# Routing half of the last layer's tokens inside the attention, with the two softmaxes combined by a ratio

## What was changed

The last layer gets groups of 8 tiles, and its first four groups (32 tiles, batches 0 to 3) are routed in the attention's loop, two batches behind it. Rows are normalised by ScalarE into one copy for each tile; it is scattered for the first choice, its two extra columns are rewritten, and it is scattered for the second. The transposes, logits and ranks use the PSUM bank of the product with V. The constants of the layers are made once and kept, and the roots of the variances are taken by GpSimd at the attention's pace.

The two maps are no longer both scaled by their sums: the second is multiplied by a ratio of the two sums and added to the first, and the remaining factor, one number per row, is applied by ScalarE to the output of the mixing product. The copy of V out of PSUM goes behind the scan, and the buffer of the incoming rows is single instead of double.

```diff
-    M = Moe(T, D, E, F)
+    first = Moe(T, D, E, F, [16] + [8] * (TILES // 8 - 2), 3)
+    last = Moe(T, D, E, F, [8] * (TILES // 8), 4)
...
 def moe_phase(...):
-            for g in range(M.EARLY):
+            for g in range(M.EARLY if first else 0):
...
 # in attention_phase
-        def dve_coef(dve, n):
+        def dve_ratio(dve, n):
             dve.wait_ge(ex_done[0], n + 1)
             dve.wait_ge(ex_done[1], n + 1)
-            nc.vector.reciprocal(rec[:, :], esum[:, n % 3, :]).then_inc(rec_done, 1)
+            k = n % 3
+            if n >= 2:
+                dve.wait_ge(pc_done, n - 1)
+            nc.vector.reciprocal(rec[:, n % 2, :], esum[:, k, :]).then_inc(rec_done, 1)
             dve.wait_ge(rec_done, n + 1)
-            dve.wait_ge(pl_done, n // TT + 1)
-            nc.vector.tensor_tensor(coef[:, n % 3, :], rec[:, :], pl[:, n // TT % 2, :], ALU.mult).then_inc(coef_done, 1)
-
-        def act_scale(act, n):
-            act.wait_ge(coef_done, n + 1)
-            nc.scalar.activation(Ex[:, n % 3, 0, :], Ex[:, n % 3, 0, :], ACT.Copy,
-                                 scale=coef[:, n % 3, 0:1]).then_inc(sc_done, 1)
+            nc.vector.scalar_tensor_tensor(out=ratio[:, k:k + 1], in0=esum[:, k, 0:1], scalar=nslam[:, 0:1],
+                                           in1=rec[:, n % 2, 1:2], op0=ALU.mult, op1=ALU.mult).then_inc(ratio_done, 1)
 
         def dve_pc(dve, n):
-            dve.wait_ge(sc_done, n + 1)
-            dve.wait_ge(coef_done, n + 1)
-            nc.vector.scalar_tensor_tensor(out=Ex[:, n % 3, 1, :], in0=Ex[:, n % 3, 1, :], scalar=coef[:, n % 3, 1:2],
-                                           in1=Ex[:, n % 3, 0, :], op0=ALU.mult, op1=ALU.add).then_inc(pc_done, 1)
...
+            nc.vector.tensor_tensor(coef[:, n % TT:n % TT + 1], pl[:, b % 2:b % 2 + 1], rec[:, n % 2, 0:1], ALU.mult)
+            dve.wait_ge(ratio_done, n + 1)
+            nc.vector.scalar_tensor_tensor(out=Ex[:, k, 1, :], in0=Ex[:, k, 1, :], scalar=ratio[:, k:k + 1],
+                                           in1=Ex[:, k, 0, :], op0=ALU.mult, op1=ALU.add).then_inc(pc_done, 1)
...
         # pe_mix
-                nc.tensor.matmul(out, xnT[:, b % 3, k], A["mixB"][:, :], start=False, stop=False)
-                i = nc.tensor.matmul(out, CT[:, pair % 2, tile_cols(j)], A["Wc"][:, :], start=False, stop=True)
+                nc.tensor.matmul(out, xnT[:, b % 3, k], A["mixB"][:, :], start=False, stop=True)
+                i = nc.tensor.matmul(psM[:, tile_cols(2 + j)], CT[:, pair % 2, tile_cols(j)], A["Wc"][:, :], start=True, stop=True)
...
+        def act_oc(act, pair):
...
+            for j in (0, 1):
+                t = 2 * p + j
+                i = nc.scalar.activation(O[:, q, t, :], psM[:, tile_cols(2 + j)], ACT.Copy, scale=coef[:, t:t + 1])
+            i.then_inc(oc_done, 1)
 
         def dve_o(dve, pair):
...
-            nc.vector.tensor_copy(O[:, q, 2 * p:2 * p + 2, :].rearrange("p t d -> p (t d)"), psM[:, 0:2 * P]).then_inc(o_done, 1)
+            nc.vector.tensor_tensor(both, both, psM[:, 0:2 * P], ALU.add).then_inc(o_done, 1)
...
+        NORM, TURN, LOGITS, EXP, TOP, RANKS, FIRST, SECOND, TABLE = 2, 3, 7, 8, 12, 15, 16, 19, 20
+        def routed(n):
+            for g in range(M.EARLY):
+                u = n - 2 * TT - TT * g
+                if 0 <= u <= TABLE + 2:
+                    yield g, u
+        def act_fnorm(act, g, c):
...
+            for t in range(4 * c, 4 * c + 4):
+                i = nc.scalar.activation(fxn[:, fslot(g) + t, 0:D], X[:, g * TT + t, :], ACT.Identity,
+                                         scale=frstd[:, g * TT + t:g * TT + t + 1], bias=fnmr[:, t:t + 1])
+            i.then_inc(fnorm_done, 1)
...
+        def dve_frow1(dve, g):
+            rows = fxn[:, fslot(g):fslot(g) + TT, :]
+            dve.wait_ge(RT.scattered[g], 16 * TT)
+            nc.vector.tensor_copy(rows[:, :, D + 1], const["ids"][:, 1, g * TT:g * TT + TT])
+            nc.vector.tensor_copy(rows[:, :, D], RT.share[:, 1, 0:TT]).then_inc(frow1_done, 1)
...
+        def psC_free(pe, n):
+            for g, u in routed(n):
+                if u in (TURN, TURN + 2):
+                    pe.wait_ge(fT_done, 2 * g + (u - TURN) // 2 + 1)
+                if u == LOGITS:
+                    pe.wait_ge(flogits_done, g + 1)
+                if u == RANKS:
+                    pe.wait_ge(RT.ranks_used, g + 1)
...
+        def dve_routing(dve, n):
+            late = sorted(routed(n), reverse=True)
+            for g, u in late:
+                if u == LOGITS:
+                    dve_flogits(dve, g)
+            for g, u in late:
+                if u == RANKS:
+                    RT.dve_route(dve, g, 5)
+                    RT.dve_route(dve, g, 6)
+                if u == LOGITS:
+                    RT.dve_route(dve, g, 0)
+                if u == TOP:
+                    RT.dve_route(dve, g, 1)
+                    RT.dve_route(dve, g, 2)
+                if u == TOP + 1:
+                    RT.dve_route(dve, g, 3)
+                if u == TOP + 2:
+                    dve_frow0(dve, g)
+                if u == SECOND - 1:
+                    dve_frow1(dve, g)
+                if TABLE <= u <= TABLE + 2 and has_table(g):
+                    RT.dve_table(dve, g, u - TABLE)
+        def pool_routing(pool, n):
+            for g, u in routed(n):
+                if u in (FIRST, FIRST + 1):
+                    pool_fscatter(pool, g, 0, u - FIRST)
+                if u in (SECOND, SECOND + 1):
+                    pool_fscatter(pool, g, 1, u - SECOND)
...
         # PE's loop
                 if t % 2 == 0 and n >= 2:
+                    psC_free(pe, n - 1)
                     pe_pv(pe, n // 2 - 1)
+                pe_routing(pe, n)
...
         # ACT's loop
-                if n + 1 < NT:
-                    act_scale(act, n + 1)
                 act_pt(act, n)
                 if n + 2 < NT:
                     act_ex(act, n + 2, 0)
+                if t % 2 == 1 and n >= 3:
+                    act_oc(act, (n - 3) // 2)
+                if n + 2 < NT:
                     act_ex(act, n + 2, 1)
+                act_routing(act, n)
...
                 if t % 2 == 1 and n >= 3:
                     act_sq(act, (n - 3) // 2)
+                act_rows(act, n)
...
         # DVE's loop
                 if n + 1 < NT:
-                    dve_coef(dve, n + 1)
+                    dve_ratio(dve, n + 1)
...
+                dve_routing(dve, n)
```

More of the change, by code:

```diff
@@ L49, in __init__ @@
         self.NB = self.quota[-1]
-        self.EARLY = 3
+        self.EARLY = early
         self.RING = 24
+        self.LONGEST = max(self.quota[g] - self.first_block(g) for g in range(len(sizes)))
         self.chunk0 = [at // 4 for at, _ in self.groups]
@@ L67, in moe_phase @@
+def moe_phase(nc, tag, persist, M, R, ins, first, aw=None):
     T, D, E, F, FS = M.T, M.D, M.E, M.F, M.FS
@@ L93, in moe_phase @@
+        wr, tri_r, ones_r, one, desc, jt, ecap, ids, spare = (const[k] for k in (
+            "wr", "tri_r", "ones_r", "one", "desc", "jt", "ecap", "ids", "spare"))
+        restarts = const["restarts"]
+        if first:
+            tri = sb("tri", [P, P])
+            jti, capi = sb("jti", [1, NB], I32), sb("capi", [P, E], I32)
+            idsi, sparei = sb("idsi", [P, 2, TILES], I32), sb("sparei", [P, NC], I32)
         blank = sb("blank", [P, NC, ROW])
-        spare, sparei = sb("spare", [P, NC]), sb("sparei", [P, NC], I32)
@@ L105, in moe_phase @@
[L105 to L110, removed]
+        lg, ex, mask, share, sidx = R.lg, R.ex, R.mask, R.share, R.sidx
@@ L135, in moe_phase @@
         logits_ready, logits_done = sem("logits_ready"), sem("logits_done")
[L136 to L140, removed]
+        rows_done, padded = sem("rows_done"), sem("padded")
         xs_in = [sem(f"xs_in{k}") for k in range(3)]
@@ L149, in moe_phase @@
         out_done = sem("out_done")
+        G0 = 0 if first else M.EARLY
+        K0 = M.chunk0[G0]
         def ring(t):
@@ L179, in pe_normT @@
         def pe_normT(pe, g, c, early):
-            k, t0 = M.chunk0[g] + c, M.groups[g][0] + 4 * c
+            k, t0 = M.chunk0[g] + c - K0, M.groups[g][0] + 4 * c
             pe.wait_ge(norm_done, k + 1)
@@ L193, in pe_logits @@
         def pe_logits(pe, g, c, early):
-            k = M.chunk0[g] + c
-            if k == 0:
+            k = M.chunk0[g] + c - K0
+            if first and k == 0:
                 pe.wait_ge(wr_in, 16)
@@ L343, in act_root @@
             nc.scalar.activation(r0[:, at:at + n], v0[:, at:at + n], ACT.Sqrt).then_inc(root, 1)
-        parts = [(0, 16), (16, 16), (32, 16), (48, 16)] if first else [(0, TILES)]
+        parts = [(0, 16), (16, 16), (32, 16), (48, 16)]
         split_at = [(0, 1), (2, 3), (4, 5), (6, 7), (), ()]
@@ L368, in dve_norm @@
                 last = max(j for j in range(G) if M.groups[j][0] < t0 + n_of(g) - M.RING)
-                dve.wait_ge(scattered[last], 16 * 2 * n_of(last))
```

(217 more changed lines are left out.)

443 lines of the change are left out of this document (248 added, 195 removed).

## What the kernel has to compute

```python
x = x + 0.5 * ffn(layernorm(x))      # 8 experts, top 2 by softmax score, hidden width 512
x = x + attn(layernorm(x))
x = x + 0.5 * ffn(layernorm(x))      # the "last layer"
# inside attn, per sequence (b):
a1 = softmax(q1 @ k1.T * sc); a2 = softmax(q2 @ k2.T * sc)
ctx = (a1 - slr_lam * a2) @ v
mixed = ssm_out + (p_medium + p_full) * (ctx @ slr_wo)
out = concat([mixed, xn]) @ mix_w
out = residual + rms(out, w_norm_out)    # and a small "bus" term per sequence
# inside ffn, per token:
scores = softmax(xt @ Wr.T); the two best experts, with shares score / (sum of the two)
out = sum over the two of share * Wd_e @ (relu(Wg_e @ xt) * (Wu_e @ xt))
```

## Where the time went without the edit

| | before |
|---|---|
| median time | 1731.4 us |
| profiled execution | 1735.52 us, its span 1733.8 us |
| PE, VectorE, ScalarE, GpSimd busy | 78%, 66%, 56%, 42% of the span |
| attention, roughly | 563 to 1165 us of the span |
| first and last expert matmul of the last layer | 1272 us, about 1676 us |
| PE, VectorE, ScalarE busy from 800 to 1000 us | 171.75, 147.85, 132.39 of 200 us |

### Its profile

The page is one execution under the profiler, slowest core; times in us unless marked ns, Lnnn a source line. Parts: engine busy times, 40 slices in busy tenths (PEclk is TensorE's granted clock), DMA queues, the critical chain, the costliest instruction groups (busy, mean ns, idle before and its releaser), DMA issues. The chain is left out here.

```text
span 1733.8 us, 22323 instructions
## 1 busy us (share of the span) xinstructions
PE 1344.7 (78%) x6294; PEld 1028.5 (59%) x6294; DVE 1151.3 (66%) x2930; ACT 971.7 (56%) x1971; POOL 721.9 (42%) x694
## 2 busy tenths in 40 slices
PE   2169999899990688888888888873169999899960
PEld 2157777777760456666666666653157777677750
DVE  7858878566652567878767777856368788566632
ACT  3236666666762557768567585731036666566740
POOL 1765777544444111222212120012756777444444
PEclk9999999999995678989878888885579999999995
DMA  9766667767633000000000000000266666766628
GB/s 306 284 212 202 218 206 230 249 210 243 220 114 106 0 25 25 1 25 25 1 1 1 1 1 1 1 1 16 83 214 208 219 213 223 251 209 237 214 76 281
DMA packets 80746, 232.04 MB, mean 134 GB/s; under 512 B 15792, under 2 KB 33008, under 8 KB 69616
## 3 DMA queue, kind: packets, MB, share of 16 engines
q1 hardware_dynamic: 62448, 193.10, 33.7%
q0 software_dynamic: 18176, 37.52, 6.0%
HBM read 171.51 MB, written 59.06 MB: 133 GB/s over the span
## 5 line engine op out<-in xcount | busy, mean ns | idle before, releaser
L563 POOL DMA_INDIRECT ytok<-ffn_ysb,ffn_rowid x312 | 317.0, 1016 | 315.9 <-ACT ffn_ysb L310 244.5
L508 DVE TENSOR_TENSOR ffn_hl<-ffn_h,ffn_hh 128x512 fp32r<-128x512 f32 x312 | 215.9, 692 | 164.7 <-ACT ffn_hh L296 162.6
L296 ACT ACTIVATE ffn_hh<-ffn_h 128x512 fp32r<-128x512 f32 x312 | 197.2, 632 | 226.6 <-DVE ffn_h L503 225.6
L557 POOL DMA_INDIRECT xsort<-ffn_xnd,ffn_sidx x256 | 262.2, 1024 | 137.4 <-issue 77.4
L503 DVE TENSOR_TENSOR ffn_h<-ffn_rg,ffn_psU 128x512 f32<-128x512 f32 x312 | 212.9, 682 | 72.2 <-PE ffn_psU L174 56.6
L289 ACT ACTIVATE ffn_rg<-ffn_psG 128x512 f32<-128x512 f32 x312 | 184.4, 591 | 74.8 <-PE ffn_psG L174 74.1
L1286 DVE TENSOR_REDUCE at_nmax<-at_psE 128x1 f32<-128x1024 f32 x128 | 150.3, 1215 | 6.7 <-PE at_psE L1280 6.3
L1307 ACT ACTIVATE at_Ex<-at_Ex,at_coef 128x1024 f32<-128x1024 f32 x64 | 73.5, 1148 | 136.1 <-DVE at_coef L1303 135.3
L1294 ACT ACTIVATE at_Ex<-at_psE,at_nmax 128x1024 f32<-128x1024 f32 x128 | 140.9, 1110 | 2.9 <-DVE at_nmax L1286 2.9
L172 PE MATMUL ffn_psG<-ffn_xsh,ffn_W 128*128 128x512 f32 x312 | 140.5, 450 | 0.0
L244 PE MATMUL ffn_psY<-ffn_hh,ffn_W 128*128 128x512 f32 x312 | 129.4, 415 | 13.7 <-ACT ffn_yTs L302 13.4
(11 more groups left out here) (255 smaller groups left out, 2816.5 us busy)
## 6 DMA issues: line engine op xcount, KB each, us to landing
ffn_W<-wsplit SPq DMA_DIRECT2D x78, 1024.0 KB, 5.2
ffn_W<-wsplit SPq DMA_DIRECT2D x78, 512.0 KB, 4.1
ffn_xs<-xsort SPq DMA_DIRECT2D x78, 260.0 KB, 3.6
wsplit<-ffn_W SPq DMA_DIRECT2D x8, 1536.0 KB, 7.6
at_yy<-ytok SPq DMA_DIRECT2D x16, 512.0 KB, 4.6
ffn_ysb<-ytok SPq DMA_DIRECT2D x16, 512.0 KB, 5.8
ffn_ysb<-in_weights SPq DMA_DIRECT2D x8, 768.0 KB, 8.4
ytok<-ffn_ysb,ffn_rowid POOLq DMA_INDIRECT x312, 4.2
```

What stands on the lines that cost most here:

```text
L296: nc.scalar.activation(hh[:, i % 2, f, :], h[:, n % 2, :], ACT.Copy).then_inc(hh_done, 1)
L508: nc.vector.tensor_tensor(hl[:, i % 2, f, :], h[:, n % 2, :], hh[:, i % 2, f, :].bitcast(F32), ALU.subtract).then_inc(hl_done, 1)
L557: pool.indirect_dma_start(xsort, bass.IndirectOffsetOnAxis(ap=sidx[:, t, r:r + 1], axis=0), xnd[:, ring(t), r, :], None).then_inc(scattere ...
L563: pool.indirect_dma_start(ytok, bass.IndirectOffsetOnAxis(ap=rowid[:, i, c:c + 1], axis=0), ysb[:, i % YR, c, :], None).then_inc(sent[i % ...
```

## Expected

The prediction took GpSimd's scatters to set the start-up's end and a loop of nearly full VectorE, ScalarE and TensorE to bound the attention. Its sum was 1731.4 - 87 - 37 - 14 + 43 + 8 = 1644 us, range 1612 to 1680.

## Timing with the edit

The kernel now needs 1.5% less time.

The kernel after takes 1706.93 us in the median of four runs (1701.55 to 1707.87) against 1731.97 us for the kernel before, measured beside it: a ratio of 0.985 (95% interval 0.9833 to 0.9868), 25.0 us faster. The profiled execution of the kernel after is its fastest, 1701.55 us with a span of 1699.8 us; that of the kernel before, at 1735.52 us, lies above its median. The two spans therefore differ by 34.0 us, 9 us more than the medians.

The account below looks back on a forecast made before the run.

Parts of the forecast that it names:

- The start-up loses about 87 us: Last layer's start-up: of 95.3 us to the first expert matmul an estimated 8 us stays, about 87 us go.
- The scaling pass that leaves ScalarE is worth 37 us: Attention: without ScalarE's 1.149 us pass a tile, counted fully on even tiles only, 32 x 1.15 = 37 us off.
- nearly full: Attention: VectorE, ScalarE and TensorE hand each tile around in a loop, each claimed to have little idle time.
- Taking V over after the scan is worth 14 us: Attention: a shorter VectorE wait, perhaps 2 us in each of seven batches, 14 us off.
- The routing exposes 43 us of VectorE and 8 us of ScalarE: Attention: 43 of 54 us of small VectorE steps and 8 of 16 us of ScalarE's normalised tiles add time.
- The attention comes out even, within some 30 us: Attention: gains of 37 and 14 us against added costs of 43 and 8 us, claimed to balance within some 30 us.
- The strongest way to the other side: Attention: routing exposed (54 + 16 us), TensorE bank waits (40 us), no scaling gain: 110 against 87, 1754 us; slower given 0.04.

## Afterwards

### Why the prediction was wrong

The prediction was 1644 us with a range of 1612 to 1680 us; the kernel after takes 1706.93 us. The direction was right, but 25 us came off instead of 87.

**The main cause.** The change moved four groups' routing from a stretch in which it was the only work into a loop that is largely paced by VectorE's fixed order, and there it cost back more than half of what the start-up gave. The two gains that were to pay for this, 37 us from a pass taken off ScalarE and 14 us from a copy that VectorE does later, were next to nothing. The last layer's start-up, from its first instruction to its first expert matmul, fell from 95.3 to 10.8 us. The attention's loop rose from 548.9 to 594.4 us, all of it in the batches that carry routing.

Two parts of the 45.5 us can be told apart. One is small VectorE steps, of the routing and of the new ratio, held up by GpSimd: with nothing changed but the start of GpSimd's large additions, so that they run beside VectorE's maxima, the loop took 579.8 us and the kernel 1690.61 us. That is 14.6 us of the loop. The other 30.9 us (579.8 less 548.9) remain with 39.1 us of plain routing steps on VectorE, four fifths of them. Two measurements support that share. With some of these steps repeated, 14.5 us more of VectorE, the loop rose by 13.2 us and the kernel by 10.9 us. And the last two of the eight batches, with 19.2 us of routing on VectorE and 0.4 us on TensorE, take 128.1 us instead of 113.2. What the routing's matmuls (13.6 us of TensorE in the loop), its scatters on GpSimd and TensorE's mean granted clock (0.82 over the loop, 0.84 before) have in the 30.9 us was not tried apart.

**The start-up loses about 87 us.** Right: 84.5 us. The block load, weights, transposes and split were put at 8 us and took 10.8 us, the load alone 5.53 us where the forecast had 2.73.

**The scaling pass that leaves ScalarE is worth 37 us.** This is the step that failed. The kernel before with the combination by a ratio alone took 1733.70 us, a ratio of 1.0007 (0.9983 to 1.0031): worth nothing. Beside the routing it is worth some 6 us by the medians: with the scaling pass put back the kernel after took 1713.02 us. The rows of the kernel before said so: ScalarE stood idle for 88.9 us ahead of 40 such passes, waiting for VectorE, and VectorE's combination, which needs the scaled map, stood idle for 0.0 us. The pass of 1.149 us ran beside two maxima of 1.215 us each that VectorE does in between, so no engine had waited for it. With the ratio alone ScalarE waited elsewhere, 92.7 us ahead of the copy of the transposed map and 17.9 us ahead of the exponentials. The prediction took "nearly full" from busy shares (ScalarE 66% from 800 to 1000 us) and priced the relief by the instruction's duration.

**Taking V over after the scan is worth 14 us.** The copy of V out of PSUM was to shorten a wait of VectorE. Wrong in the same way. With the copy put back ahead of the scan the kernel took 1707.10 us. The wait that it shortened (26.6 us over five batches in the kernel before) stood at VectorE, but TensorE's next preparing step also waits for that copy, and the time came back one tile later.

**The routing exposes 43 us of VectorE and 8 us of ScalarE.** The sum of 51 us is near the 45.5 us measured, but by luck, as its parts are not. ScalarE's share is nothing that can be seen: with each of its row tiles normalised twice the kernel took 1702.02 us. VectorE's 54 us were counted from plain steps; in the kernel after they were 55.5 us, of which 16.4 us went when GpSimd's additions started later: some 39.1 us of plain steps, and a hold by GpSimd that the prediction had not seen. Four steps of the new ratio were held too.

**The attention comes out even, within some 30 us.** Its loop came out 45.5 us longer, because the two gains of 51 us on paper were none, while the routing's price was real.

**What the sum left out.** Between the last combination and the start of the last layer 7.5 us were added. About 2 us are the roots of the last two batches, which GpSimd now takes behind the last statistics (they end 2.1 us after VectorE's last step). The rest is a wait between the two phases: 6.6 us from the last instruction of the attention to the first of the last layer, where the kernel before had 1.1 us. The trace shows what fills it: the drain, the instruction that closes the attention on GpSimd, lasts 7.01 us and ends 5.3 us after GpSimd's last root. All six kernels with the routing in the attention have this drain of 7.0 us, the two without have one of 2.43 us, which ends ahead of VectorE's last step. Why it is longer was not tried.

**The strongest way to the other side.** It put the time at 1754 us, with all of the routing exposed, nothing gained from the scaling pass, and TensorE waiting 2.5 us for its PSUM bank at each of 16 uses. Of this, exposed routing and a scaling pass without gain came true in part. That TensorE waits for its bank does not show: in the kernel after no recorded idle time of TensorE stands directly ahead of the 32 products with V.

### What to carry to other kernels

An engine's instruction is worth its duration only if the engine isn't already waiting ahead of it and something else waits for its result; read the idle column of that very row first, then that of the row that uses the result, and let the engine that ends the wait be the one whose work you count. Work that is moved into a loop costs what it adds to the engine that paces the loop, here about four fifths of its VectorE time, however idle the other engines look. When a piece of work was timed to run beside another, such as GpSimd's additions beside VectorE's maxima, tie it to the start of that other work rather than to the event that used to come just ahead of it, since anything put between the two makes them collide.

### What the runs showed of the hardware

A VectorE step on 64 elements a partition, 0.27 us as a rule, took 2.27 us when a GpSimd addition of 1024 elements a partition (2.36 us) had begun just ahead of it, and it ended 0.13 us after the addition. The hold lasted to the end of GpSimd's instruction, whatever the size of the step: one on 8 elements of a single partition, 0.15 us as a rule, was held to 2.27 us as well. Twelve small steps in the attention's loop lasted 2.0 to 2.9 us, and all of them read two operands from SBUF; the maxima, which read PSUM only, kept 2.35 us a pair beside such an addition. In nine of the twelve the addition is recorded as begun ahead of the step; in three it begins 0.35 to 0.44 us after the step's start, right behind a scatter of GpSimd. A scatter alone did not hold such a step: the ratio's kept its 0.22 us beside one of 0.96 us.

The Trainium skill, "SBUF — State Buffer", section "Who interferes with whom", says that a VectorE instruction with two SBUF inputs contends with a GpSimd instruction that reads SBUF, and calls the port pair that the two share an exclusive lock. The traces agree, with 2.27 us against 0.27 us. Starting the additions later took 16.4 us out of the routing's 195 small steps.
